# Last chunk's expert sum moved from GpSimd to TensorE, and one row of six PSUM banks in the first layer

### What is the reference?

```python
def _L1_ffn_ref(inputs, gate_w, gate_b, expert_w, expert_b):
    x = inputs.reshape(-1, d)                                   # 2048 tokens, d = 128
    gate_logits = softmax(x @ gate_w + gate_b)                  # 8 experts
    weights = gate_logits * (gate_logits >= 0.1)
    weights = weights / wsum                                    # sum of the weights, 0 replaced by 1
    for e in range(E):
        out = out + weights[:, e:e + 1] * (x @ expert_w[e] + expert_b[e])

x = layernorm(x + L0_attn(x))      # causal, 8 heads of 128 by way of 32 latents, 2 groups
x = layernorm(x + L0_ffn(x))       # blockwise FP4 quantised linears, silu gate, 352 wide
x = layernorm(x + L1_attn(x))      # not causal, 16 heads of 8, 4 groups
x = layernorm(x + L1_ffn(x))       # the experts above
```

### What was edited?

In the last chunk the order of steps is now `closing`: seven expert products are issued before the transposes of the weights. All eight stay as weighted products in four TMP buffers (two more lie over V1), and a new item "added" for each tile of 128 tokens accumulates bias, residual and the eight weighted products in one bank by matmuls with the identity. VectorE takes the statistics of each tile as its bank is full, and normalises from PSUM. The other chunks keep the sum on GpSimd. In layer 0, scores and side items share a row of six banks.

```diff
+AHEAD = 7
-        TMP = [x[:, 0:NE * D].rearrange("p (e d) -> p e d", e=NE) for x in (qa, qc)]
+        TMP = [x[:, 0:NE * D].rearrange("p (e d) -> p e d", e=NE)
+               for x in (qa, qc, V1[:, 0:NT // 2, :, :].rearrange("p t g l -> p (t g l)"),
+                         V1[:, NT // 2:NT, :, :].rearrange("p t g l -> p (t g l)"))]
...
-        SIDE_BANKS, SCORE_BANKS = (0, 1, 2, 3), (6, 7)
-        ALL_BANKS = (5, 6, 7, 0, 1, 2, 3)
+        SIDE_BANKS = (0, 1, 2, 3)
+        ROW = ((6, 7, 0, 1, 2, 3), (5, 6, 7, 0, 1, 2, 3))
...
+        def closing(c):
+
+            products = [("expert", q, half, c) for q in range(QT) for half in range(2)]
+            return ([("on1", c), ("y1", c), ("norm2", c), ("x3T", c), ("logits", c), ("gate_exp",), ("gate_w",)]
+                    + products[:AHEAD] + [("gwT", c)] + products[AHEAD:] + [("added", q, c) for q in range(QT)]
+                    + [("stats", c), ("final", c)])
...
-                yield from carry + out_copies(outs) + outs + interleave(chunk1(c), [])
+                yield from carry + out_copies(outs) + outs + closing(c)
...
-            shared = shared or is_score and step[1] == 1
-            if shared:
-                bank = ALL_BANKS[turn % len(ALL_BANKS)]
-                turn += 1
-            elif is_score:
-                bank = SCORE_BANKS[len(bank_of_score) % len(SCORE_BANKS)]
-            else:
-                bank = SIDE_BANKS[len(bank_of_side) % len(SIDE_BANKS)]
+            if is_score and row != ROW[step[1]]:
+                turn, row = 0, ROW[step[1]]
+            bank = row[turn % len(row)]
+            turn += 1
...
+                elif kind == "added":
+                    q = item[1]
+                    nc.tensor.matmul(bank[:, 0:D], GWT[:, q, :], eb[:, :], start=True, stop=False)
+                    nc.tensor.matmul(bank[:, 0:D], ident, R[:, q, :], start=False, stop=False)
+                    for e in range(NE):
+                        if e % 4 == 0:
+
+                            pe.wait_ge(*released(weighted_at[q, e // 4]))
+                        last = nc.tensor.matmul(bank[:, 0:D], ident, TMP[q][:, e, :], start=False, stop=e == NE - 1)
...
+                elif kind == "added":
+                    added_banks.append(bank_of_side[k])
+                    added_counts.append(released(k)[1])
+                    last_stats[:] = [v.bn_stats(ST[:, item[1], :], bank[:, 0:D])]
...
-                    dve.wait_ge(summed, n.tiles + cnt.tiles + 2)
-                    statistics(ACC)
+                    if step[1] < NC - 1:
+                        dve.wait_ge(summed, n.tiles + cnt.tiles + 2)
+                        statistics(ACC)
+                    else:
+                        gathered_statistics(last_stats[0])
...
+                    dve.wait_ge(rstd_ready, n.rstd + cnt.rstd)
+                    for q in range(QT):
+                        i = v.tensor_scalar(OUT[:, q, :], ps[:, added_banks[q], 0:D], MV[:, q, 0:1], RS[:, q:q + 1],
+                                            ALU.subtract, ALU.mult)
+                        i.then_inc(side_free[added_banks[q]], 1)
+                    dve.wait_ge(side_free[added_banks[-1]], added_counts[-1])
+                    v.engine_nop().then_inc(tile_out, 1)
```

More of the change, by code:

```diff
@@ L268, in chunk1 @@
             return (gaps("5 2 5 4 2 4 4 1 1 1 1 0 2 2 0", [("on1", c), ("y1", c), ("norm2", c), ("x3T", c), ("logits", c),
[L269 to L272, removed]
+                         ("gate_exp",), ("gate_w",), ("expert", 0, 0, c), ("expert", 0, 1, c), ("gwT", c), ("ebias", c),
+                         ("sum", 0), ("expert", 1, 0, c), ("expert", 1, 1, c), ("sum", 1)])
+                    + gaps("2 2 0 2 2 0 4 3", [("expert", 2, 0, c), ("expert", 2, 1, c), ("sum", 2), ("expert", 3, 0, c),
+                                               ("expert", 3, 1, c), ("sum", 3), ("stats", c), ("final", c)]))
+        def closing(c):
[3 more added lines that the diff above has]
+                    + [("stats", c), ("final", c)])
         fold = [("wqT", 0), ("wqT", 1), ("wupT",), ("fold_q",), ("fold_o",)]
@@ L496, in needs @@
                     "k1": [("x2T",), ("w1T",)], "v1": [("x2T",)], "q1": [("x2T",), ("w1T",)],
-                    "logits": [("x3T",)], "ebias": [("gwT",)]}.get(kind, [])
+                    "logits": [("x3T",)], "ebias": [("gwT",)], "added": [("gwT",)]}.get(kind, [])
         def is_made(step):
@@ L560, in build @@
         freed_by = [(side_free[b], 1) if b in SIDE_BANKS else None for b in range(8)]
-        uses, turn, shared = [1] * 4 + [0] * 4, 0, False
+        uses, turn, row = [1] * 4 + [0] * 4, 0, SIDE_BANKS
         for step in program:
@@ L780, in side_item @@
                 elif kind == "expert":
-                    q, e = item[1:]
+                    q, e, _ = item[1:]
+                    weighted_at[q, e] = k
                     last = nc.tensor.matmul(bank[:, :], X2T[:, q * P:(q + 1) * P], ew[:, 4 * e:4 * e + 4, :],
                                             start=True, stop=True)
+                elif kind == "added":
[6 more added lines that the diff above has]
+                        last = nc.tensor.matmul(bank[:, 0:D], ident, TMP[q][:, e, :], start=False, stop=e == NE - 1)
                 elif kind == "pad":
@@ L820, in products @@
                                  start=kt == 0, stop=kt == key_tiles(layer, c) - 1).then_inc(pv_done, 1)
-            q_at, clips_at = {}, [0]
+            q_at, clips_at, weighted_at = {}, [0], {}
             def walk(steps, n, lag):
@@ L1187, in quantise @@
                     v.engine_nop().then_inc(end, 1)
+            added_banks, added_counts, last_stats = [], [], []
             def statistics(src):
@@ L1192, in statistics, with gathered_statistics @@
                     i = v.bn_stats(ST[:, q, :], src[:, q, :])
-                link(i)
+                gathered_statistics(i)
+            def gathered_statistics(last):
+                link(last)
                 for q in range(QT):
@@ L1308, in chunk_item @@
                 elif kind == "expert":
-                    q, half = item[1:]
+                    q, half, c = item[1:]
+                    closing_now = c == NC - 1
                     if half == 0:
-                        dve.wait_ge(summed, n.tiles + cnt.tiles + 1)
-                    v.tensor_tensor(TMP[q % 2][:, 4 * half:4 * half + 4, :], tiles,
+                        dve.wait_ge(summed, n.tiles + cnt.tiles + (2 if closing_now else 1))
+                    v.tensor_tensor(TMP[q if closing_now else q % 2][:, 4 * half:4 * half + 4, :], tiles,
                                     GW[:, q, 4 * half:4 * half + 4].unsqueeze(2).broadcast_to([P, 4, D]),
@@ L1364, in bankless @@
                 elif kind == "stats":
-                    dve.wait_ge(summed, n.tiles + cnt.tiles + 2)
-                    statistics(ACC)
+                    if step[1] < NC - 1:
[3 more added lines that the diff above has]
+                        gathered_statistics(last_stats[0])
                 else:
                     dve.wait_ge(stored, 16 * (n.chunks + cnt.chunks))
-                    normalise(OUT[:, :, :], ACC, n.rstd + cnt.rstd).then_inc(tile_out, 1)
+                    if step[1] < NC - 1:
+                        normalise(OUT[:, :, :], ACC, n.rstd + cnt.rstd).then_inc(tile_out, 1)
+                        return
+                    dve.wait_ge(rstd_ready, n.rstd + cnt.rstd)
[5 more added lines that the diff above has]
+                    v.engine_nop().then_inc(tile_out, 1)
             def walk(steps, n, lag):
@@ L1409, in walk @@
                         side_item(step, n, k, cnt)
-                        if kind not in ON_ACT:
+                        if kind not in ON_ACT + ("added",):
                             own, own_kind = k, kind
```

### Where does the old version spend its time?

The page is one execution under the profiler, slowest core; times in us unless marked ns, Lnnn a source line. Parts: engine busy times, 40 slices in busy tenths (PEclk is TensorE's granted clock), DMA queues, the critical chain, the costliest instruction groups (busy, mean ns, idle before and its releaser), DMA issues.

```text
span 1400.1 us, 19133 instructions
## 1 busy us (share of the span) xinstructions
PE 1272.8 (91%) x6337; PEld 556.0 (40%) x6337; DVE 1051.3 (75%) x2243; ACT 830.0 (59%) x1633; POOL 183.2 (13%) x299
## 2 busy tenths in 40 slices
PE   5699989999999965899999999999999999999885
PEld 3354445445443432433333433343433334334332
DVE  4667886887654558678888888899788888989423
ACT  3234436455455420178888666788666787788760
POOL 5110111103020120100000113000111000000033
PEclk8669999999999976689999999999999999999995
DMA  4110100000000000000000000000000000000000
GB/s 105 24 24 23 23 1 4 21 23 1 1 1 1 1 1 0 0 1 1 1 1 1 1 1 8 1 2 1 1 1 9 1 1 2 1 1 1 1 8 8
DMA packets 10738, 10.85 MB, mean 8 GB/s; under 512 B 2856, under 2 KB 7520, under 8 KB 10640
## 3 DMA queue, kind: packets, MB, share of 16 engines
q1 hardware_dynamic: 9632, 8.84, 2.5%
q0 software_dynamic: 1008, 0.79, 0.3%
HBM read 3.66 MB, written 1.05 MB: 3 GB/s over the span
## 4 chain that ended last, share of the span: by engine, by line
PE 72%; DVE 16%; ACT 4%; issue 4%; POOL 2%; SPq 1%; DMA 1%; DVEq 0%; POOLq 0%; ACTq 0%
PE ps L819 24%; PE ps L800 15%; PE ps L720 10%; DVE MP L1260 7%; PE ps L796 6%; PE ps L725 3%; PE ps L782 2%; ACT PR L1016 2%; PE ps L716 2%; PE ps L749 1%; DVE ps L1257 1%; PE ps L731 1%; PE ps L760 1%; PE ps L685 1%; POOL qc L1102 1%
## 5 line engine op out<-in xcount | busy, mean ns | idle before, releaser
L1016 ACT ACTIVATE PR<-ps 128x512 f32<-128x512 f32 (+2 forms) x1344 | 697.8, 587 | 371.7 <-PE ps L796 193.9
L1260 DVE TENSOR_REDUCE MP<-ps 128x1 f32<-128x512 f32 x1216 | 764.0, 682 | 141.9 <-PE ps L720 91.8
L819 PE MATMUL ps<-PR,V 128*32 128x512 f32 (+2 forms) x2688 | 433.8, 602 | 1.0 <-POOL PR L1095 0.6
L720 PE MATMUL ps<-KO,Q 64*128 64x512 f32 x1024 | 385.9, 467 | 18.3 <-DVE MP L1260 11.1
L800 PE MATMUL ps<-Q,KO 64*128 64x512 f32 x1024 | 340.9, 446 | 8.8 <-DMA Q<-MR 5.8
L800 PEld LDWEIGHTS ps<-Q,KO 64*128 64x128 f32 x1024 | 160.6, 186 | 292.9 <-issue 137.2
L720 PEld LDWEIGHTS ps<-KO,Q 64*128 64x128 f32 x1024 | 174.2, 191 | 101.2 <-DVE MP L1260 38.0
L725 PE MATMUL ps<-KO,QO 96*128 96x512 f32 (+2 forms) x320 | 125.5, 434 | 24.9 <-DVE QO L1241 10.0
L796 PE MATMUL ps<-QO,KO 97*128 97x512 f32 (+3 forms) x320 | 140.5, 453 | 3.6 <-DMA QO<-MR 2.4
L819 PEld LDWEIGHTS ps<-PR,V 128*32 128x32 f32 (+1 forms) x2688 | 74.1, 115 | 126.2 <-issue 59.9
L796 PEld LDWEIGHTS ps<-QO,KO 97*128 97x128 f32 x320 | 60.7, 196 | 129.7 <-ACT PR L1016 81.4
(11 more groups left out here) (191 smaller groups left out, 796.5 us busy)
## 6 DMA issues: line engine op xcount, KB each, us to landing
QO<-Q SPq DMA_DIRECT2D x72, 64.0 KB, 2.0
Q<-MR SPq DMA_DIRECT2D x64, 2.0 KB
result<-V SPq DMA_DIRECT2D x4, 256.0 KB, 2.3
H<-in_L_attn_wq SPq DMA_DIRECT2D x1, 512.0 KB, 3.5
HQT<-in_L_attn_wo SPq DMA_DIRECT2D x1, 512.0 KB, 5.9
ew<-in_L_ffn_expert_w POOLq DMA_DIRECT2D x1, 512.0 KB, 4.3
bq<-in_L_attn_bq POOLq DMA_DIRECT2D x12, 0.1 KB, 3.5
wd<-in_L_ffn_w_down SPq DMA_DIRECT2D x1, 176.0 KB, 4.8
```

What stands on the lines that cost most here:

```text
L720: last = nc.tensor.matmul(bank[:, :], Q1[rows, buf, h // 2, q * P:(q + 1) * P], KO1[rows, g, kc * QC:(kc + 1) * QC], start=True, stop=True)
L819: nc.tensor.matmul(dst, VO[layer][:, kt, g, :], PR[:, u % NP_RING, q0:QC], start=kt == 0, stop=kt == key_tiles(layer, c) - 1).then_inc(pv_ ...
L1016: nc.scalar.activation(PR[:, u % NP_RING, q0:QC], ps[:, bank_of_score[u], q0:QC], ACT.Exp, scale=SCALE[layer]).then_inc(exp_done, 1)
L1260: v.tensor_reduce(MP[:, buf, h, q, kc:kc + 1], bank[:, 0:w], AX, ALU.max).then_inc(free, 1)
```

### How fast was the old version?

| | |
|---|---|
| measured time, median of 3 | 1398.73 us (1397.93 to 1403.2) |
| profiled execution, its own time | 1401.86 us |
| its span | 1400.1 us |
| TensorE matmul busy | 1272.8 us (91%), mean granted clock 0.932 |
| VectorE, ScalarE, GpSimd busy | 1051.3, 830.0, 183.2 us |
| 1340 to 1400 us | TensorE busy 38.99, VectorE 21.63, GpSimd 23.33 of 60 us, granted clock 0.76 |
| 530 to 560 us (end of layer 0) | TensorE busy 13.51, VectorE 28.77 of 30 us, granted clock 0.64 |

### What was predicted before the run?

It took the kernel after the last attention product as one serial chain, about 40 us long. About -0.5 us there and -0.5 us in layer 0 gave 1397.8 us, range 1393.5 to 1403.

### What happened to the run time?

Change in run time: -0.43%.

| | before | after |
|---|---|---|
| median (runs) | 1398.95 us (16) | 1396.7 us (16; 1388.76 to 1399.37) |
| ratio, 95% interval | | 0.9957 [0.9945, 0.9969] |
| span of the profiled execution, its own time | 1400.1, 1401.86 us | 1397.6, 1399.37 us |

The change makes the kernel 0.43% faster, about 6 us by the ratio and 2.25 us by the medians; the medians hide that four of the 16 executions after took 1388.8 to 1389.0 us and the other twelve 1396.0 to 1399.4 us. Those twelve alone have a median of 1397.65 us, 1.3 us under before, so a good part of the 6 us rests on the four.

What follows compares the result with a forecast made beforehand.

Steps and rivals of the forecast that it cites:

- layer 0's term: Layer 0, where scores and side items come to share a row of six banks: -0.5 us, give or take 3.
- Banks hardly bound it: Layer 0, 40 to 570 us: TensorE waited only 2.2 us on masked maxima and 1.3 us on ScalarE.
- three banks instead of four: Layer 0: in the shared row, maxima get three banks instead of four when mixed with scores, which gain depth.
- The tail: After the last attention product: TensorE's additions end where GpSimd's ended, one statistics instruction replaces four; net about -0.5 us.
- The term for 40 matmuls: Sums at the kernel's end: 40 matmuls of 128x128 take 10 to 11.6 us, ending at 1392.6 to 1394.2.
- The full clock: Kernel's end: unbroken TensorE work begins near 1370.5, so the clock should be back near 1377.6.
- The end of layer 0: Near 500 to 560 us, only side work left: six banks let TensorE run ahead, but VectorE's quantisation sets pace.
- The way to slower: Layer 0: VectorE burst blocks TensorE after six mixed items, not eight; final narrow matmuls at half clock: 1409 us; slower 0.10.

### Why was the prediction wrong, and where it was right?

**The main cause of the outcome is the shared row of six banks in layer 0.** Put alone into the kernel before, it measured a ratio of 0.9971 [0.9954, 0.9988]; the new tail alone measured 1.0002 [0.9991, 1.0012]. In the trace the row saved 3.2 us between the 49th and the 257th score of layer 0 (277.93 to 274.71 us) and took TensorE's idle time there from 14.68 to 11.17 us, with its busy time unchanged (263.25 and 263.54 us). This repeats: three traces of kernels with the row took 274.70 to 274.72 us there, two with the old banks 277.93 and 278.10.

**The step that failed: the size of layer 0's term.** The forecast was 1397.8 us, practically no change, with -0.5 us, give or take 3, for layer 0. The time, 1396.7 us, lies in the range of 1393.5 to 1403, and a change within 0.5% had been given 0.82. But the ratio's interval lies wholly below 1 (4 to 8 us of gain), and layer 0 gave 3.7 us between its first and its eighth (last) row maximum: 366.64 us before, 362.99 with the row alone, 362.91 in a second trace of the changed kernel. That is seven times the term, and just past the 3.5 us that its give or take allows. Two readings led there.
- "Banks hardly bound it" rested on two rows of waits between 40 and 570 us: 2.2 us for masked maxima and 1.3 us for ScalarE. The list was longer. TensorE also waited for the release of unmasked maxima (L1260), at the matmuls of layer 1's (L720) and layer 0's maxima (L725):

```profile
PE ps L720 <- DVE MP L1260: 7.3, 8, 1.7
PE ps L725 <- DVE MP L1260: 1.3, 5, 0.5
```

  And the weight loads of the scores waited for ScalarE's release 82 times between 60 and 411 us (58.1 us, most of it beneath other matmuls), against 34 times with the row alone. Nor do named waits bound the effect. Those that name a maximum's bank fell by only 1.1 us in the window of 278 us (4.1 to 3.0). In it the waits of the quantised transposes fell from 3.8 to 3.2 us as well, and that of the value projection for ScalarE (1.2 us) left the list. My reading is that a wait is booked to whoever came last, and its effect goes on: TensorE comes late to the next side item, VectorE and ScalarE get their input late, and the next transposes and products wait for those. No run isolates this chain. The stretch's whole idle time, 14.7 us, was the better bound.
- It counted "three banks instead of four" for maxima in a shared row. A fixed three and three measured what a split like that costs: 1.0159 [1.0145, 1.0174], 8.6 us more in the window. The shared row is no such split. Both kinds take its six banks in turn, so a burst of side items can hold up to six where it had four, and a burst of scores six where it had two. How often bursts do so, no run counts. Fixed shares are steep on both sides: with five side banks and one for scores the window took 327.0 us, and waits for ScalarE's release came to 34.8 us. Five shared banks (280.3 us) nearly equal six fixed ones (277.9).

The Trainium skill, on the page Perfetto Trace Analysis, section Optimization Strategy, says that consistent bubbles can mean too little SBUF or PSUM for the next tile. The traces agree in this sense: TensorE's idle time in the window fell from 14.7 to 11.2 us when each kind of work could reach six banks, and rose to 41.6 us when scores had one.

**The tail was read rightly, to half a microsecond.** The prediction said that the sums on TensorE would end where GpSimd's had, and that three statistics instructions off the path would leave about -0.5 us. From the copy of the last transposed attention result to the final normalisation the kernel took 35.93 us before and 35.25 with the new tail alone (35.24 in the second trace of the whole change). The term for 40 matmuls was 10 to 11.6 us; at 2.62 us for ten it is 10.5. With the new tail alone TensorE's sums ended 31.7 us after the start of that copy (1394.23 less 1362.49), where GpSimd's had ended after 32.0 us (1393.46 less 1361.45). The full clock was expected back about 7.1 us after the logits began (1370.5 to 1377.6), although the same text read 7.5 us from the trace before; it came after 7.5. So the 36 more matmuls on TensorE merely took GpSimd's place on the chain, and the gain that might be expected from dropping GpSimd's last additions was given back at once.

**The end of layer 0 gave nothing, as said.** Behind its last score (near 494 us before) only side items are left, and six banks let TensorE run ahead, but VectorE's quantisation sets the pace. From the last row maximum of layer 0 to the next one that follows it, 184.9 us passed before and 185.1 after. TensorE's wait at layer 1's first maxima, for the release of a bank, did fall, from 7.3 to 4.5 us between 40 and 570 us, and bought nothing. The windows of about that stretch, before and after (us; then busy us and instructions of TensorE, its weight loads, VectorE, ScalarE and GpSimd; granted clock; DMA):

```profile
411.00:595.00 184.00, 146.44 (x488) 66.72 (x485) 114.34 (x264) 60.02 (x119) 23.07 (x33) 0.80 0.00 1
```

```profile
408.00:593.00 185.00, 140.01 (x490) 63.86 (x490) 114.81 (x266) 60.40 (x120) 23.36 (x33) 0.82 0.00 1
```

The same work in the same time: TensorE's wait before its transposes of quantised data rose instead (from 16.1 to 19.1 us for four waits).

**The way to slower did not come.** It held that the narrow matmuls of the sum would run at half clock, about 20 us, and that a VectorE burst would block TensorE after six mixed items. The 40 matmuls ran at full clock in 10.5 us. Scores did wait 1.3 us for VectorE's release in layer 0, where no such wait was listed before, and the rest outweighed it.

**What stays open is the size.** The first measurement gave 0.9957 [0.9945, 0.9969], the repetition on another occasion 0.9985 [0.9975, 0.9995]; the traces' 4.2 us (0.9970) lie between. Four of the first 16 executions of the changed kernel took 1388.8 to 1389.0 us, two of 12 of the row alone 1389.5 and 1389.7, and none of the other kernels with about this time did. The mean granted clock was higher in these (0.942 against mostly 0.937; 0.937 to 0.938 against 0.930 to 0.933 with the row alone), but it does not settle the cause: the highest means on record, 0.946, belong to two of the longer executions of the changed kernel (1399.37 and 1399.14 us). In which stretch the short ones save their 7 us no trace shows, since no profiled execution was one of them. Without the short executions the median is 1.3 us under before in the first measurement (1397.65 against 1398.95), and 3.2 us with the row alone (1398.2 against 1401.37).

### What carries over to other kernels?

Where two kinds of work take turns on PSUM banks in an uneven order, try one shared row before tuning a fixed split: here it was worth 3.2 us, and the neighbouring splits cost 8.6 and up to 49 us in the same stretch. Judge what banks can give by all of the idle time of the engine that fills them, not by the waits that name a release; and what a worse split can cost is more than idle time, as 6.3 of the 8.6 us came as longer busy time. Before moving a sum to another engine, put its new end beside the old one; here both came out within a microsecond.

### What did the runs show of the hardware?

The granted clock moves the time of one and the same program by microseconds. Between two row maxima of layer 1, where both kernels do the same work, the trace before (first) and after read (us; then busy us and instructions of TensorE, its weight loads, VectorE, ScalarE and GpSimd; granted clock; DMA):

```profile
1022.14:1080.23 58.09, 56.47 (x280) 21.02 (x279) 47.81 (x87) 37.20 (x70) 12.32 (x15) 0.94 0.02 5
```

```profile
1020.62:1076.58 55.96, 54.30 (x279) 20.51 (x279) 47.66 (x86) 37.11 (x70) 12.33 (x15) 1.00 0.02 6
```

2.1 us for a granted clock of 0.94 instead of 1.00; the repeated run of the changed kernel had the longer form (58.09 us). The first value projection of layer 0 took 1.03 us in the trace before and 1.81 us in the trace after, from the same start at 19.65 us. So a single pair of traces must be compared by stretches at equal clock, and by my estimate from these rows differences of spans under about 3 us say little here. The Trainium skill, page TensorE: Matmul & The Clock Gate, section What's actually happening, says that the number of slow matmuls at a start is run-variable; these durations agree.

The recorded clock itself needs care near the start. Both traces give 1.00 at that value projection, where one took nearly twice as long as the other. From 40 to 50 us the record says 0.50 before and 1.00 after, though two matmuls of 96x512 took 1.02 us in both (from 44.38 and from 46.06 us). A mean granted clock of a whole execution can thus be too high, by my estimate by some thousandths in the trace after (0.946): its matmuls took about 26 us in the first 46, which the record has at 1.00.

That one score bank costs up to 49 us in a stretch of 278, although ScalarE is busy for only half of it before (136.75 of 277.93 us), was not expected either. TensorE waited 34.8 us, 77 times, for ScalarE to release the one bank: the round from TensorE to ScalarE and back is what a second bank hides.
